# Rank steps of a router in one block, and a two-place ring for ScalarE's copies

### What is the reference?

```python
scores = softmax(xf @ gate_w.T)
biased = scores + gate_b
_, idx = lax.top_k(biased, 2)
w = take_along_axis(scores, idx, axis=-1)
rw = zeros((T, 8)).at[arange(T)[:, None], idx].add(w)
h = silu((einsum('td,edh->teh', xf, w1) + b1) * (einsum('td,edh->teh', xf, w3) + b3))   # h: 176 wide
oe = einsum('teh,ehd->ted', h, w2) + b2
y = einsum('te,ted->td', rw, oe)
z = _expert(xf, sw1, sb1, sw3, sb3, sw2, sb2)      # the shared expert, same form
return y + z
```

### What does the change do?

The two `order` pieces, six rank steps of VectorE, stand directly behind `rank`, ahead of chunk 0, instead of one behind chunk 0 and one behind chunk 1. The buffer `ha` has two places instead of three, so ScalarE's copy of chunk n waits for VectorE's product of chunk n - 2 instead of n - 3. No instruction is added or removed, and the work of TensorE keeps its order.

```diff
-LATE = (once("route", "rank") + [("chunk", 0), ("order", FIRST), ("chunk", 1), ("order", LAST)]
+LATE = (once("route", "rank") + [("order", FIRST), ("order", LAST), ("chunk", 0), ("chunk", 1)]
         + [("chunk", n) for n in range(2, 6)] + once("turn_rw"))
...
-        ha = sb("ha", P, 3, S)
+        ha = sb("ha", P, 2, S)
...
                         act.wait_ge(ab_ps, n + 1)
-                        act.wait_ge(*held_back(u_ready, n - 2))
-                        act.activation(ha[:, n % 3], late_bank("chunk", n)[:, 0:S], idn, scale=0.5,
+                        act.wait_ge(*held_back(u_ready, n - 1))
+                        act.activation(ha[:, n % 2], late_bank("chunk", n)[:, 0:S], idn, scale=0.5,
...
-                        v.scalar_tensor_tensor(hu[:, n], late_bank("chunk", n)[:, S:2 * S], wc("b3", IN_TURN[n], IN_TURN[n] + 1), ha[:, n % 3],
+                        v.scalar_tensor_tensor(hu[:, n], late_bank("chunk", n)[:, S:2 * S], wc("b3", IN_TURN[n], IN_TURN[n] + 1), ha[:, n % 2],
```

### What does the profiler show before the change?

How to read it: one execution, slowest core, us unless ns; L and a number is a source line. 1 busy time by engine, 2 the same in 40 slices (tenths; PEclk the granted TensorE clock), 3 DMA queues, 4 the chain that set the end, 5 groups by cost and what they waited for, 6 DMA issues and landing times.

```text
span 120.0 us, 2677 instructions; the slowest of 8 cores (119.5 to 120.0 us)
## 1 busy us (share of the span) xinstructions
PE 109.0 (91%) x1072; PEld 84.7 (71%) x1072; DVE 74.6 (62%) x199; ACT 49.1 (41%) x125; POOL 29.2 (24%) x54
## 2 busy tenths in 40 slices
PE   7999779999999999898999998888787999999990
PEld 3566567777767875586896896664465888888980
DVE  0543884556471727899998189379283886777631
ACT  4045379788886014111100543148111577353100
POOL 5219994000000000795781401100002000000000
PEclk9999999999999999999999999999999998888887
DMA  3277799950000000000000000000000000000001
GB/s 64 65 127 240 234 379 347 326 184 5 5 0 0 5 5 0 0 0 5 0 3 0 0 0 5 0 0 0 0 0 0 5 3 0 0 0 0 0 0 44
DMA packets 1486, 6.16 MB, mean 51 GB/s; under 512 B 185, under 2 KB 962, under 8 KB 1346
## 3 DMA queue, kind: packets, MB, share of 16 engines
q1 hardware_dynamic: 1250, 5.80, 15.5%
q10 hardware_dynamic: 224, 0.19, 0.5%
HBM read 5.86 MB, written 0.13 MB: 50 GB/s over the span
## 4 chain that ended last, share of the span: by engine, by line
PE 78%; DVE 11%; ACT 5%; issue 4%; DVEq 0%; POOL 0%; POOLq 0%
PE bank L1408 12%; PE spread L1164 5%; PE bank L1143 5%; PE spread L1183 4%; PE bank L1385 4%; PE bank L1383 4%; PE bank L1412 3%; PE bank L1253 3%; PE bank L1358 3%; PE bank L1359 3%; PE spread L1359 2%; PE spread L1358 2%; ACT pm L484 2%; PE spread L1209 2%; DVE nmx L748 2%
## 5 line engine op out<-in xcount | busy, mean ns | idle before, releaser
L1408 PE MATMUL bank<-idle 128*128 128x256 f32 (+2 forms) x70 | 16.9, 365 | 1.6 <-DVE x L805 0.6
L1408 PEld LDWEIGHTS bank<-idle 128*128 128x128 f32 x70 | 11.8, 200 | 8.1 <-issue 1.4
L748 DVE TENSOR_REDUCE nmx<-bank 128x2 f32<-128x512 f32 x16 | 10.3, 686 | 8.0 <-PE bank L1151 8.0
L484 ACT ACTIVATE pm<-bank,nmx 128x256 f32<-128x256 f32 x32 | 12.6, 488 | 3.3 <-DVE nmx L748 3.3
L1164 PE MATMUL spread<-w,pm 128*128 128x128 f32 x64 | 9.1, 280 | 1.5 <-ACT pm L484 1.4
L490 ACT ACTIVATE pT<-spread 128x512 f32<-128x512 f32 x16 | 8.9, 595 | 3.3 <-PE spread L1164 3.0
L1143 PE MATMUL bank<-kT,qbd 64*64 64x256 f32 x128 | 9.6, 388 | 0.0
L1164 PEld LDWEIGHTS spread<-w,pm 128*128 128x128 f32 x64 | 6.9, 141 | 2.6 <-ACT pm L484 2.2
L608 POOL TENSOR_TENSOR rs_b<-ve_b,expo 128x1 f32<-128x1 f32 x2 | 1.1, 558 | 28.9 <-DVE ve_b L794 28.4
L1151 PEld LDWEIGHTS bank<-tkw,qr 64*64 64x64 f32 x128 | 5.0, 133 | 1.9
L1385 PEld LDWEIGHTS bank<-w,hu 128*128 128x128 f32 x32 | 5.7, 223 | 0.6
(11 more groups left out here) (292 smaller groups left out, 241.0 us busy)
## 6 DMA issues: line engine op xcount, KB each, us to landing
w<-wpack_dram SPq DMA_DIRECT2D x1, 3944.0 KB, 15.6
tv<-rel_v_rows_dram SPq DMA_DIRECT2D x1, 736.0 KB, 7.1
r<-rpack_dram SPq DMA_DIRECT2D x1, 264.0 KB, 7.2
w<-wpack_dram SPq DMA_DIRECT2D x1, 263.0 KB, 2.7
r<-rpack_dram SPq DMA_DIRECT2D x1, 136.0 KB, 5.7
out_dram<-xo SPq DMA_DIRECT2D x2, 64.0 KB, 1.7
w<-wpack_dram SPq DMA_DIRECT2D x1, 125.0 KB, 3.4
w<-wpack_dram ACTq DMA_DIRECT2D x1, 125.0 KB, 4.2
```

The source lines that it names most:

```text
L484: a = act.activation(pm[:, s % 2, c, j], score_banks[s % 2][c][:, j * S:(j + 1) * S], exp, bias=nmx[:, i:i + 1])
L748: v.tensor_reduce(nmx[:, i:i + 2], score_banks[n % 2][c][:].rearrange("p (j k) -> p j k", j=2), AX_X, ALU.max, negate=True).then_inc(max_r ...
L1408: mm(bank_[:, 0:cols], idle[:, 0:P], idle[:, 0:cols], start=True, stop=True)
```

### How long did it take before?

| | before |
|---|---|
| time, median of 3 runs | 121.62 us (121.6 to 123.5) |
| time of the profiled execution | 121.79 us |
| its span, slowest core | 120.0 us (119.5 to 120.0) |
| TensorE matmul busy | 109.0 us, 91% |
| VectorE busy | 74.6 us, 62% |
| ScalarE busy | 49.1 us, 41% |
| GpSimd busy | 29.2 us, 24% |
| chain that ended last | PE 78%, DVE 11%, ACT 5%, issue 4% |

### What was predicted before the run?

TensorE was taken to set the end of the last stage. The chunk 4 loss of 0.32 us and 0 to 0.1 at the first join summed to 0.32 to 0.42, with the clock 0.4 to 0.5: 122.05 us, range 121.6 to 122.5.

### Faster or slower?

The edit saved 1.1% of the run time.

The changed kernel took 121.23 us (median of 18 runs, 119.58 to 122.73), the kernel before beside it 121.78 us (18 runs, 121.47 to 123.69). The ratio is 0.9891, with a 95% interval of 0.9864 to 0.9918: 1.1% faster, where 0.4% slower was forecast. The medians understate the change: in 12 of the 18 executions one core, or two, ended at 119.3 us or later, some 1.8 us behind the others. In the profiled one of them this is a core whose TensorE warmed up late, ahead of anything that the change touches. Of the 18 executions of before 6 lie as high above the rest. The six executions of the changed kernel without such a core took 119.58 to 120.06 us, the other twelve of before 121.47 to 122.24, so the change is better read core by core. All eight cores of the profiled execution before had spans of 119.5 to 120.0 us.

The account below looks back on a forecast made before the run.

Parts of the forecast that it names:

- The step that failed: Last stage, after the first join: TensorE leads again at granted clock 0.8 instead of 1.0, each delayed tenth costing 0.12.
- the way out: TensorE's short pause lets the clock fall later than 99 us; each microsecond gained returns about 0.2, three make 121.5 us.
- VectorE's block of rank steps: Six rank steps ahead of VectorE's first product take 1.44 us plus an estimated 0.12; it ends near 96.46, not 94.89.
- The pause at chunk 4: TensorE's chunk 4 waits for VectorE's first product, starting near 96.52 instead of 96.29; about 0.32 us lost.
- The first join: TensorE's first join, shifted from 101.20 to 101.52, just meets VectorE's second-tanh product, ending at 101.26; 0 to 0.1 us more.
- The ring of two: It holds ScalarE's third copy until VectorE's first product is done, 0.1 us that slack takes up.

### Why was the prediction wrong?

The forecast was 122.05 us, 0.4% slower, in a range of 121.6 to 122.5; measured were 121.23 us against 121.78, 1.1% faster.

- **The main cause: the granted clock of TensorE.** Before, it fell from 1.00 to 0.81 near 99 us and stayed there to the end; each slot of two 256-column products took 0.53 us instead of 0.43. After the change it stayed at 1.00 on all cores of the profiled execution. The change lets VectorE's first product come late, so TensorE, which needs the bank that this product frees, stands still for 0.17 us ahead of chunk 4. This pause is the cause, and two kernels show it from both sides. The count is of pairs of cores (0 and 1, 2 and 3, ...) whose mean granted clock came out under 0.98. With the change in place and the pause filled by one more real product, 33 of 40 pairs lost the clock again; on the same chip 70 of 76 lost it with the kernel before, and none of 16 with the new order of the rank steps alone. With the kernel before and only a wait of TensorE at that place, which put chunk 4 at 4.14 us behind chunk 0 instead of 3.54, none of 16 pairs lost it, beside 49 of 52 without the wait on the same chip, and the ratio was 0.9838.
- **What the clock gives and what the pause costs.** A core that loses the clock takes 119.7 us with the kernel before. On a chip where the kernel before kept the clock, its cores 0 to 3 took 116.9 us. So the fall costs 2.8 us, and the changed kernel, at 117.6, pays 0.7 of them back in waits (the difference is taken across two chips). Net 2.1 us a core. Within the two profiled executions TensorE's last stage went from 24.35 to 22.34 us. The median moved by 0.55 us only, as a core was late by about 1.8 us in 12 of the 18 executions, against 6 of 18 that show one for the kernel before; without such a core the changed kernel took 119.6 to 120.1 us and the kernel before 121.5 to 122.2. The change acts from 92.5 us on and can't make a core late at 7 us. So the 12 against 6 is luck, or comes of late cores that the kernel before hides (last section); the runs don't tell which.
- **The step that failed** is the sentence that from the first join on TensorE leads again at a granted clock of 0.8, where each delayed tenth costs 0.12. It took the clock of the kernel before as a given of the new one. The prediction did name the way out, that the pause lets the clock fall later, but sized it at three microseconds of better clock, 0.6 us, and did not put it into the sum; the clock did not fall later, it did not fall at all in 71 of 72 pairs.
- **VectorE's block of rank steps.** Forecast: the first product ends 3.71 us behind the start of chunk 0 (96.46 - 92.75). Measured about 3.82: it started at 95.87, 0.48 for one such product, less 92.53. Right in kind, 0.11 short: the six steps in a block took 1.66 us (94.21 to 95.87), where 1.44 and an estimated 0.12 were counted.
- **The pause at chunk 4.** Forecast: a start at 3.77 us behind chunk 0 and a loss of 0.32 us. Measured 3.87, and the second product of the chunk 4.41 behind (96.94 - 92.53) against 3.97 before, a loss of 0.44. The mechanism was right, and the miss is the same tenth.
- **The first join.** Forecast: it just meets VectorE's product with the second tanh. Measured: that product ended at 101.12 (100.44 + 0.68) and the join started at 101.18. It does meet it, but TensorE came there at the full clock and could have started near 101.05 (100.61 + 0.44).
- **A wait that was not forecast.** At the full clock TensorE is done early enough to wait for VectorE's product with the tanh of the sixth pair of chunks: the last join of a pair starts at 110.31, 0.31 us after TensorE could have (109.56 + 0.44). At 0.81 this wait was hidden.
- **The ring of two.** Forecast as 0.1 us that slack takes up. Right: the ring of two alone gave a ratio of 0.9995 (0.9941 to 1.0049), and the new order with the ring of three gave the same 117.6 us a core.

The Trainium skill (TensorE: Matmul & The Clock Gate, Part 1) describes a limiter that takes an all-core kernel with dense products to 13/16 of 2.4 GHz and holds it there while the load lasts. The 0.81 of this case's rows agrees with the level. The page's advice to budget 1.95 GHz for such a kernel would have meant the clock of before in the changed kernel too, and there the runs decide otherwise.

**What stays open.** A shorter wait of TensorE alone, with chunk 4 at 3.92 us behind chunk 0, still left 5 of 20 pairs without the clock, though with the change, at 3.87, one of 72 pairs and on another chip one of 16 lost it, and with the new order alone, at 3.86 and on the same chip as the short wait, none of 16. In the short-wait run the clock fell before the first join, so the waits at the joins are not the difference. ScalarE was busy 1.41 us between 95 and 97 us with the short wait, 0.73 with the order alone and 0.57 with the change, which may be a part. It is not needed after a longer pause (1.51 us with chunk 4 at 4.14, and no pair fell) and not enough without one (0.61 us with the pause filled by the real product, and the clock fell); between these it was not tried alone. With 20 and 16 pairs the difference itself is not certain. Open, too, are the falls of a few microseconds on the chip where the kernel before lost little: there all 38 pairs of the cores 4 to 7 had a core with a mean clock of 0.994 or less, 13 of 20 with a longer wait of TensorE ahead of chunk 4, and 7 of 22 with the change and a product of zeros in its pause.

### What carries over to other kernels?

Where the granted clock falls inside a dense last stage, its later course belongs to the sum as a term of its own: here a start of chunk 4 that was 0.33 us later, 0.7 us with all that follows from it, bought 2.8 us of clock. Test it by a wait of TensorE alone and by a fill of the gap, and count the cores and executions that kept the clock, since the slowest core sets the time and one chip may not show the effect at all. A saving in a stage at 0.81 is also partly an illusion: once the clock is back, waits on the other engines that it had hidden come out.

### What did the runs show of the hardware?

- **The clock falls in pairs of cores.** In none of the 138 executions with times of single cores did one core of a pair (0 and 1, 2 and 3, ...) keep a mean of 0.98 or more with a mean under 0.98 on its partner. With the short wait of TensorE alone, cores 4 and 5 had means of 0.966 and 0.968 while 6 and 7 of the same die had 1.000. The Trainium skill (TensorE: Matmul & The Clock Gate, Part 1) says that the limiter takes the whole die; here the unit was the pair. The pairs that kept their clock in spite of dense work mostly were out of step. With the kernel before on the two chips where it loses the clock, and with the ring of two alone, 12 of 29 pairs whose cores ended 1.3 us or more apart kept it (for instance 119.7 beside 117.0 us), and 1 of the 139 others. So a late core can save the clock of its pair, end at 119 or 120 us and not be the slowest, which hides it in the time of the kernel before. It does not explain the gain of the change: with it 56 of the 57 pairs in step kept the clock as well.
- **Zeros do not protect.** With one product of zeros in the pause the clock still fell in 28 of 44 pairs. The same part of the Trainium skill says that operands of zeros alone do not trip the limiter; no run here was all zeros, and one product of zeros between real ones was not enough.
- **Chips differ.** The same kernel before lost the clock in 70 of 76 pairs on one chip, in 49 of 52 on another, and in none of 76 on a third; there the cores 4 to 7 had means of about 0.99, with some microseconds at a lower clock, and the cores 0 to 3 stayed near 1.00. The gain of this change was measured on the first kind of chip; on the third the change itself was not run.
- **The warm-up can cost one core about 1.8 us.** In the profiled execution after the change, a slot of two 256-column products near 8 us took 0.85 us on core 4 (8.45 - 7.60) and 0.47 on core 5 (7.17 - 6.70), about half the clock (1.2 instead of 2.4 GHz by these durations), though the granted clock of these stretches is given as 1.00. Core 4 ended at 119.4 us, the other cores at 117.6 in the median. Core 4, then core 5, timeline of TensorE:

```profile
7.60 1.06 PE L1067 MATMUL bank<-xnT,w 128*128 128x256 f32 x2
8.45 1.06 PE L1068 MATMUL bank<-xnT,w 128*128 128x256 f32 x2
...
6.70 0.63 PE L1067 MATMUL bank<-xnT,w 128*128 128x256 f32 x2
7.17 0.59 PE L1068 MATMUL bank<-xnT,w 128*128 128x256 f32 x2
```
